# The order of VectorE's work in the tails of two local-attention layers

### Which function is being tuned?

```python
def _layer(x, wqkv, qs, ksc, wo, lg, lb, w1, b1, w2, b2):
    h = shift_token(x)
    ...
    o = local_attention(q, k, v)
    o = o.transpose(0, 2, 1, 3).reshape(b, n, INNER)
    x = x + o @ wo
    h = shift_token(x)
    mu = h.mean(-1, keepdims=True)
    var = h.var(-1, keepdims=True)
    h = (h - mu) / jnp.sqrt(var + 1e-05) * lg + lb
    h = h @ w1 + b1
    a, g = jnp.split(h, 2, axis=-1)
    h = a * jax.nn.gelu(g, approximate=False)
    x = x + h @ w2 + b2
    return x
```

### What does the change do?

In the tail of each local layer VectorE now runs `add_attention` and `early_features` of tile 1 ahead of `centre_and_scale` of tile 0. The operations, their tiles and the programs of the other engines are as they were.

```diff
@@ -1482,9 +1482,9 @@
                 late_features(l, 0)
                 moments_of(0)
                 variance(0)
-                centre_and_scale(l, 0)
                 add_attention(l, 1)
                 early_features(l, 1)
+                centre_and_scale(l, 0)
                 late_features(l, 1)
                 moments_of(1)
                 variance(1)
```

### Where does the old version spend its time?

The page is one execution under the profiler, slowest core; times in us unless marked ns, Lnnn a source line. Parts: engine busy times, 40 slices in busy tenths (PEclk is TensorE's granted clock), DMA queues, the critical chain, the costliest instruction groups (busy, mean ns, idle before and its releaser), DMA issues.

```text
span 142.4 us, 2947 instructions; the slowest of 8 cores (137.9 to 142.4 us)
## 1 busy us (share of the span) xinstructions
PE 123.4 (87%) x1141; PEld 74.5 (52%) x1141; DVE 81.3 (57%) x319; ACT 62.6 (44%) x130; POOL 37.6 (26%) x62
## 2 busy tenths in 40 slices
PE   7585999999999889999887948989888967999793
PEld 2233876552234443445336636657575835578492
DVE  2457467990222458854673895375644694475472
ACT  3013076589998814100504722644345531454240
POOL 8451240799100011130210760010110461010300
PEclk9999559999999999999999995599999998699999
DMA  3899998000000000000000000000000000000001
GB/s 64 179 314 290 316 329 316 15 5 0 0 5 2 0 5 0 0 0 2 0 0 5 0 0 5 0 2 5 0 0 0 0 5 5 2 0 0 5 0 37
DMA packets 1886, 6.80 MB, mean 48 GB/s; under 512 B 208, under 2 KB 1104, under 8 KB 1488
## 3 DMA queue, kind: packets, MB, share of 16 engines
q1 hardware_dynamic: 1872, 6.62, 15.4%
HBM read 6.48 MB, written 0.13 MB: 46 GB/s over the span
## 4 chain that ended last, share of the span: by engine, by line
PE 65%; DVE 20%; POOL 4%; issue 4%; DMA 3%; ACT 2%; SPq 1%; DVEq 0%; POOLq 0%
PE bank L387 14%; PE bank L476 7%; PE bank L643 5%; PE bank L748 4%; PE bank L463 4%; POOL sml L312 3%; PE bank L410 3%; DMA x_in<-in_x 3%; PE bank L555 2%; PE bank L756 2%; PE bank L710 2%; PE bank L422 2%; PE bank L572 2%; PE bank L696 2%; DVE norm_miss L1020 1%
## 5 line engine op out<-in xcount | busy, mean ns | idle before, releaser
L387 PE MATMUL bank<-warm 128*128 128x512 f16 x158 | 38.0, 390 | 1.7 <-DVE tiny_col L1096 1.0
L387 PEld LDWEIGHTS bank<-warm 128*128 128x128 f16 x158 | 15.4, 101 | 19.9 <-issue 2.5
L312 POOL TENSOR_TENSOR sml<-sml,half_powers 128x4 f32<-128x4 f32 (+1 forms) x9 | 7.9, 874 | 39.1 <-DVE sml L1232 19.0
L884 ACT ACTIVATE room<-bank 128x1024 f32<-128x1024 f32 (+1 forms) x20 | 15.8, 867 | 1.3 <-PE bank L463 1.1
L935 ACT ACTIVATE p_loc<-bank,less_logit,q_inv 128x128 f32<-128x128 f32 x20 | 7.5, 459 | 9.8 <-DVE less_logit L1361 9.8
L476 PE MATMUL bank<-room,v_aug 128*32 128x256 f32 (+1 forms) x160 | 10.9, 348 | 0.0
L643 PE MATMUL bank<-k_loc,q_loc 32*64 32x128 f32 x160 | 8.6, 377 | 0.6 <-POOL q_loc L370 0.6
L367 POOL TENSOR_TENSOR room<-room 128x512 f32<-128x512 f32 (+1 forms) x4 | 4.6, 1139 | 15.9 <-DVE room L1326 15.9
L643 PEld LDWEIGHTS bank<-k_loc,q_loc 32*64 32x64 f32 x160 | 6.7, 190 | 2.3 <-issue 1.4
L1206 DVE COPY o_raw<-bank 128x256 f32<-128x256 f32 (+1 forms) x5 | 1.9, 371 | 8.9 <-PE bank L476 8.8
L463 PE MATMUL bank<-q_pad,k_T 64*128 64x512 f16 (+1 forms) x40 | 6.8, 343 | 0.1
(11 more groups left out here) (262 smaller groups left out, 248.7 us busy)
## 6 DMA issues: line engine op xcount, KB each, us to landing
pack_layer<-in_layer SPq DMA_DIRECT2D x1, 1625.0 KB, 17.3
pack<-in_layer SPq DMA_DIRECT2D x1, 1625.0 KB, 20.3
pack_local<-in_local SPq DMA_DIRECT2D x1, 1028.0 KB, 12.1
pack_post<-in_post SPq DMA_DIRECT2D x1, 706.0 KB, 8.5
pack_pre<-in_pre SPq DMA_DIRECT2D x1, 640.0 KB, 6.4
pack_ada<-in_ada SPq DMA_DIRECT2D x1, 387.5 KB, 4.9
x_in<-in_x SPq DMA_DIRECT2D x4, 64.0 KB, 2.6
out<-x_layer SPq DMA_DIRECT2D x2, 64.0 KB, 1.6
```

The source lines that it names most:

```text
L312: pool_v.tensor_tensor(y, a, exponent.to_broadcast([P, *like]), ALU.pow).then_inc(q["root_s"], 1)
L387: mm(bk(spare), warm[:, :], warm[:, :].unsqueeze(1).to_broadcast([P, 4, P]), start=True, stop=True)
L884: ac(probs[:, n % 3, :, 0:width], bank[:, 2 * (n % 2):2 * (n % 2) + 2, 0:width], ACT.Exp, scale=2.0 ** (-2 * EXP_SCALE_BITS) / math.sqrt(H ...
```

### What were the times without the change?

| what | value |
|---|---|
| median of 3 runs | 143.99 us (143.36 to 144.19) |
| the profiled execution, its own time | 144.16 us |
| its span, on the slowest core (core 7) | 142.4 us |
| the spans of its 8 cores | 137.9 to 142.4 us |
| PE busy | 123.4 us (87%) |
| DVE busy | 81.3 us (57%) |
| ACT busy | 62.6 us (44%) |
| POOL busy | 37.6 us (26%) |
| chain that ended last | PE 65%, DVE 20%, POOL 4%, issue 4% |
| mean granted TensorE clock, core 7 | 0.940 |

### What happened to the run time?

Run time went down by 1.1%.

| | before | changed | ratio, with 95% interval |
|---|---|---|---|
| 38 runs each | 144.32 us | 143.12 us | 0.9894 (0.9865 to 0.9924) |
| timed again (experiment 5) | 144.40 us | 142.95 us | 0.9899 (0.985 to 0.9948) |

The medians are those of all runs, and the ratios leave out every run that took over 1.5% longer than the fastest, or in which one die's cores had a lower granted clock and took over 1% longer than the other die's. The kernel became faster by 1.06% by that ratio (144.32 x 0.0106 = 1.53 us). The prediction was 142.9 us, 1.06 us less than the time before it.

The account below looks back on a forecast made before the run. Both tails were taken as bound by a chain from the centring of tile 0 through the addition of tile 1 to TensorE's shift, transposition and feed-forward matmuls. Gains of 2 x 0.53 = 1.06 us made 142.9 us, range 142.2 to 143.8.

Parts of the forecast that it names:

- The addition would start 0.04 us behind its product, at 100.94 us, and the shift at 101.27: First tail, tile 1: the addition runs during the centring's wait, at 100.94 instead of 101.50 us; the shift moves from 101.83.
- The centring of tile 0 moves 0.27 us back and has room: First tail, VectorE: the centring starts near 101.5, ends near 101.86 us, some 0.8 us before the transposition of tile 0.
- The late statistics move forward with the shift, and both gains reach the end: Both tails: late statistics and centring of tile 1 follow the earlier shift; gains of 0.50 to 0.56 us each reach the output.
- The size, 2 x 0.53 = 1.06 us: Both tails together: TensorE's idle time ahead of the shift is nearly all won, 1.06 us in total, which makes 142.9 us.
- The strongest way to a slower kernel: Second layer arrives earlier, lowered clock hits other matmuls of the slowest core: 2.8 us more, giving 145.7 us; slower, chance 0.06.

Follow-up runs that it names:

- experiment 5: The changed kernel timed again with no edit, against the kernel before on the same chip: 142.95 against 144.40 us, ratio 0.9899 (0.985 to 0.9948).

### Why was the prediction right, and how far its size held?

**The main cause.** VectorE runs its program in order. The addition of tile 1 stood behind the centring of tile 0, which waited for GpSimd's power, although its own input, the output product of tile 1, was there 0.6 us sooner. TensorE's shift of tile 1 waits for that addition, and all of the tail behind it waits for the shift. In the changed kernel the addition starts 1.85 us after that of tile 0 instead of 2.41, the shift 2.19 instead of 2.74, and TensorE's idle time of 0.50 us ahead of the shift is gone. That is 0.55 us in each of the two tails. Four further kernels isolate it. With the order changed in one layer alone (the first in one kernel, the second in another), the tail of that layer was 0.55 us shorter and the other tail as before. With the addition alone moved ahead, and the early statistics left behind the centring, both tails kept the whole 0.55 us. With three more filler matmuls ahead of the shift in the changed kernel, the addition was as early but the shift again at 2.73 us, and only 0.12 us a tail was left.

**The addition would start 0.04 us behind its product, at 100.94 us, and the shift at 101.27.** Right: 1.85 and 2.19 us after the addition of tile 0, which the core of the kernel before started at 99.09, put them at 100.94 and 101.28.

**The centring of tile 0 moves 0.27 us back and has room.** Right: 2.41 instead of 2.15 us. It ends at 101.44 + 0.34 = 101.78 us, and its reader starts at 102.59 us, 0.81 us later; the prediction said some 0.8. The run with the addition alone moved ahead gave the centring its 0.26 us back and gained nothing by it.

**The late statistics move forward with the shift, and both gains reach the end.** Right: the centring of tile 1 came at 4.22 instead of 4.78 us, the last addition of the first layer at 9.12 instead of 9.67 us. The slowest cores, both at a mean clock of 0.940, have 142.4 and 141.3 us.

**The size, 2 x 0.53 = 1.06 us.** It held. In the tails it is 0.55 each, 1.10 together. At equal clock (a straight line of span against mean granted clock over the cores of all runs) the kernel is 1.13 +- 0.11 us faster. The ratio of the two kernels says more, 1.53 us (1.10 to 1.95), and 1.46 us in a second comparison. A part of that excess comes from the runs that the ratio is taken over. In the first comparison 28 of the 38 runs of the changed kernel took less than 145 us, and the ratio counts 15 of them, with a median of 142.68 us; the 13 that it leaves out took 142.0 to 143.8 us. Which runs of the kernel before it counts is not on record. With all runs under 145 us, 24 before and 28 changed, the means are 143.91 and 142.78 us: 1.13 us less (0.81 to 1.47 if the runs are drawn anew). In the second comparison, with 10 and 5 such runs, they are 144.14 and 142.78 us, 1.36 us less.

That the absolute 142.9 us came within 0.2 us of the measured 143.12 is in part luck: the prediction started from 143.99 us, the median of 3 runs, and the kernel before took 144.32 us in 38.

**The strongest way to a slower kernel, a lowered clock that falls on other matmuls of the slowest core, did not come.** The granted clock of the slowest core over the span, in 40 slices and tenths of full speed, first before the change (core 7), then after it (core 6):

```profile
PEclk9999559999999999999999995599999998699999
PEclk9998569999999999999999995599999998699999
```

It falls three times in both, from about 14, 86 and 120 us on; two of the three falls lie ahead of everything that the change moved, and in both tails the clock was 1.00. What can be laid to the change is the third. Length times (1 - granted clock), between the first tail and the second, was 1.8 us on six and 3.5 us on two of the 8 cores before. On the 14 cores with a mean clock of 0.936 or more in two runs of the changed kernel it was 1.7 us on eight, 3.4 us on five and nothing on one. The mean is 2.2 us in both kernels. Ahead of the first tail it ranged from 1.8 to 7.1 us before the change and from nothing to 7.1 us after it. So whether a core ends at 0.940 is mostly decided before the changed code runs, and these traces show no gain by the clock. They are few, so a small one is not excluded.

Of the runs on record with all their core clocks at 0.936 or more, 8 of 34 of the changed kernel had no core at 0.941 or less (they took 142.0 us), and none of 10 of the kernel before; by chance alone that comes about in one such comparison in ten. For the 38 runs of the kernel before the core clocks are not on record, but two of them took 142.74 and 142.77 us. Its other runs took 1.75 to 1.84 us more than the span of their slowest core, which leaves 141.0 us as an estimate of the span, and no core of it at 0.940 had less than 141.3 us. So the kernel before seems to have had such runs too.

### What carries over to other kernels?

When an engine waits in its program for another engine (here for a power on GpSimd), look at what stands behind the wait and is already ready. If TensorE waits for it, it belongs ahead of the wait. Before moving it, check two things: that the engine which will be released has nothing else to run in that time (its idle time just before the released instruction is about what can be won: it read 0.50 us here, and 0.55 us was won), and that what is pushed back still ends ahead of its reader. On a chip whose cores are granted different clocks, compare distances within one core, which resolve 0.03 us, or cores of the same mean clock; the times of runs resolved half a us here. And ask over which runs a ratio was taken.

### What did the runs show of the hardware?

The shift of tile 1 took less time behind busy fillers than behind a wait. From the shift's start to the transposition of tile 0 passed 1.36 us both before the change and after it (2.74 to 4.10, 2.19 to 3.55), and 1.25 us with five fillers (2.73 to 3.98). With five fillers its first weights were loaded from 101.53 us, 0.21 us ahead of its first matmul at 101.74, while fillers still ran; without them the two rows of L734, weights and matmuls, start in the same 0.01 us. The 0.11 us is somewhat less than one load of a 128x128 f32 tile (two took 0.30 us). The Trainium skill, "TensorE: Matmul & The Clock Gate", section "Architectural detail: the array is 16× 32×32, not 1× 128×128", says that TensorE's queue can pull a weight load ahead of matmuls in flight. The trace agrees: the load went ahead while the fillers were running.

The same section says that the queues of VectorE and ScalarE are strictly first in, first out. This case agrees, with its number: an addition whose input was ready at 100.90 us started at 101.50, behind a centring that waited 0.67 us.

The mean granted clock of most undisturbed cores took one of few values (0.940, 0.951, 0.963, 0.975, 0.988, 1.0), and one step of about 0.012 was worth 1.1 us of span. That is as much as the whole change brings. A mean of 0.940 was no steady 0.940: core 7 of the kernel before was granted 1.00 for most of the span and 0.50 (1.2 GHz) at 16 to 20 and at 88 to 92 us. Ahead of each of its three falls TensorE had been partly idle: it was busy for 0.8 of the 2 us from 10 to 12, 0.8 of the 2 us from 82 to 84, and 1.0 of the 2 us from 116 to 118 us.

What the order is worth depends on the clock. In the run with only the first layer changed, four cores (2, 3, 6 and 7) were granted 0.81 all through both tails. On them the addition of tile 1 came 2.09 us after that of tile 0 in the new order and 2.46 us in the old, and the transposition of tile 0 at 4.07 and 4.43 us. The run with only the second layer changed has the same distances on its two such cores, with the tails exchanged. So the gain was 0.36 us a tail there, instead of 0.55. The new order waits for TensorE's product, whose eight matmuls took 1.36 us instead of 1.16; the old one waits for GpSimd's power, which took 0.56 us at either clock.
